# Graph transformer layer: query and skip rows made in the edge stage, output groups made in the drain

**Trace summary.** How to read it: one execution, slowest core, us unless ns; L and a number is a source line. 1 busy time by engine, 2 the same in 40 slices (tenths; PEclk the granted TensorE clock), 3 DMA queues, 4 the chain that set the end, 5 groups by cost and what they waited for, 6 DMA issues and landing times. The chain is left out here.

```text
span 2405.1 us, 59954 instructions
## 1 busy us (share of the span) xinstructions
PE 1883.3 (78%) x11541; PEld 1311.3 (55%) x11542; DVE 1896.5 (79%) x4847; ACT 1641.6 (68%) x5236; POOL 1708.3 (71%) x1755
## 2 busy tenths in 40 slices
PE   6777777877787778777777888787878777877869
PEld 2334555655565555555555555565556555555544
DVE  7767877887787878778877887788878787877866
ACT  4455776776677677767666776677667667776736
POOL 5327777777777777777777777777777777777714
PEclk9898999999999999999999999999999999999979
DMA  8866444444444444444444444444444444444428
GB/s 238 236 176 183 123 117 121 118 120 119 121 118 120 118 121 117 119 118 119 119 119 122 119 121 118 121 119 119 117 122 118 118 119 121 119 117 119 111 79 244
DMA packets 425639, 312.84 MB, mean 130 GB/s; under 512 B 280975, under 2 KB 370556, under 8 KB 425078
## 3 DMA queue, kind: packets, MB, share of 16 engines
q0 software_dynamic: 81984, 225.10, 32.8%
q1 hardware_dynamic: 343350, 85.12, 16.0%
HBM read 279.20 MB, written 34.48 MB: 130 GB/s over the span
## 5 line engine op out<-in xcount | busy, mean ns | idle before, releaser
L713 POOL DMA_INDIRECT kvr<-kv_rows,erec x1664 | 1614.4, 970 | 507.8 <-issue 494.7
L1009 PE MATMUL p_e<-we,at 128*128 128x512 f32 x832 | 483.3, 664 | 416.5 <-DVE val L844 413.2
L839 DVE TENSOR_TENSOR kvr<-kvr,p_e 128x512 f32<-128x512 f32 x416 | 283.9, 683 | 381.2 <-DMA kvr<-kv_rows,erec 248.1
L1020 PEld LDWEIGHTS p_qd<-qt,st 128*128 128x128 f32 x3328 | 428.7, 200 | 244.0 <-issue 243.3
L904 ACT ACTIVATE onehot<-iota_f,erec 128x128 f32<-128x128 f32 x1664 | 526.4, 389 | 8.6 <-DMA erec<-item_edges 8.6
L1020 PE MATMUL p_qd<-qt,st 128*128 x3328 | 489.1, 292 | 0.0
L1043 PE MATMUL p_ag<-wv,onehot 128*128 128x132 f32 x3280 | 462.7, 283 | 26.1 <-DVE acc L741 16.3
L741 DVE TENSOR_TENSOR acc<-acc,p_ag 128x132 f32 x1640 | 457.6, 279 | 32.2 <-PE p_ag L1043 22.3
L1043 PEld LDWEIGHTS p_ag<-wv,onehot 128*128 128x128 f32 x3280 | 416.3, 195 | 38.5 <-DVE acc L741 26.4
L933 ACT ACTIVATE wv<-val,ex 128x33 f32<-128x33 f32 x1664 | 394.7, 313 | 8.9 <-issue 8.9
L1009 PEld LDWEIGHTS p_e<-we,at 128*128 128x128 f32 x832 | 128.5, 194 | 497.0 <-issue 403.1
(11 more groups left out here) (147 smaller groups left out, 1297.4 us busy)
## 6 DMA issues: line engine op xcount, KB each, us to landing
kvr<-kv_rows,erec POOLq DMA_INDIRECT x1664
araw<-in_edge_attr_dram SPq DMA_DIRECT2D x1536, 16.0 KB
kv_rows<-nodes SPq DMA_DIRECT2D x13, 896.0 KB, 4.4
skip<-skip_rows SPq DMA_DIRECT2D x24, 256.0 KB, 3.4
x<-in_x_dram SPq DMA_DIRECT2D x24, 256.0 KB, 3.7
out_dram<-res SPq DMA_DIRECT2D x24, 256.0 KB, 2.7
skip_rows<-nodes SPq DMA_DIRECT2D x13, 448.0 KB, 5.7
xs<-in_x_dram SPq DMA_DIRECT2D x29, 128.0 KB, 3.4
```

What stands on the lines that cost most here:

```text
L713: nc.gpsimd.indirect_dma_start(out=kvr[:, s % SLOTS, i, :], out_offset=None, in_=kv_dram, in_offset=bass.IndirectOffsetOnAxis(ap=erec[:, j ...
L839: V.tensor_tensor(kpart, kpart, pe_, ALU.add).then_inc(k_done, 1)
L1009: T.matmul(p_e[:], at[:], we4[:].rearrange("a i c -> a (i c)"), start=True, stop=True).then_inc(e_ps, 1)
L1020: last = T.matmul(p_qd[:, i * P:(i + 1) * P], st[:, i, :], qt[:, bass.ds(blocks[i], 1), :].rearrange("p a d -> p (a d)"), start=True, stop ...
```

**Timings so far.**

| what | value |
|---|---|
| median of three runs | 2391.97 us (2388.87 to 2400.85) |
| span of the profiled execution, which is that execution's own time | 2405.1 us |
| first stage, to GpSimd's first instruction of the edge stage | 0 to 156.9 us |
| first and last gather of keys and values start at | 159.5 and 2280.2 us |
| last addition into `acc` (VectorE) ends at | 2323.4 us |
| output stage | 2323.7 to 2405.1 us |
| TensorE, VectorE, ScalarE, GpSimd busy | 78%, 79%, 68%, 71% |
| TensorE's granted clock, 2280 to 2340 us and 2340 to 2380 us | 0.74 and 1.00 |
| share of the DMA engines' time, 40 to 80 us, 1000 to 1500 us, 2360 to 2380 us | 0.94, 0.46, 0.98 |

**Reference program.**

```python
# x [12500, 128], src and dst [200000] (dst sorted), edge_attr [200000, 32], all float32 or int32
h = relu(layernorm(x))
q, k, v = h @ Wq + bq, h @ Wk + bk, h @ Wv + bv            # 4 heads of 32
e = edge_attr @ We
kj, vj = k[src] + e, v[src] + e
alpha = (q[dst] * kj).sum(per head) / sqrt(32)
ex = exp(alpha - segment_max(alpha, dst)[dst])
agg = segment_sum(vj * ex, dst) / (segment_sum(ex, dst) + 1e-16)
out = agg + (h @ Wskip + bskip)
out = out + gelu(gelu(out @ W1 + b1) @ W2 + b2)
result = x + out
```

**Patch.** The first stage multiplies by two matrices (keys, values) and keeps the transposed rows `ht` of all blocks, in the memory of `acc`. Queries and skip rows are made from them in the edge stage: four pairs of blocks ahead of its first step, and up to four pairs after each of the first 12 steps, before the sums begin; TensorE and VectorE do this work, and SyncE stores the skip rows. `acc` is cleared as `ht` is used up. The pass over the index tables' end moves from after the fourth of seven pairs of chunks to after the sixth. GpSimd's fills at the start of the edge stage move to VectorE. `output` is gone: its 25 groups run as ticks, two in each of the 13 draining steps, and what is left after them. The draining steps use two PSUM banks for the sums in place of four.

```diff
+WID = 4
+NOUT = -(-NB // WID)
+FETCH = 9
+RESB = 8
+OB = 4
+GONE = 4
...
 def index_and_nodes
-                dve.wait_ge(qkvs_ps, n + 1)
-                    pq = p_q[k % 2]
-                    V.tensor_tensor(nodes[:, ch, u, :], pq[:, 0:3 * D], bias4[:, 0:3 * D], ALU.add)
-                    V.tensor_tensor(qt[:, bass.ds(n, 1), :].rearrange("p a d -> p (a d)"), pq[:, 3 * D:NQ], bias4[:, 3 * D:NQ], ALU.add
-                                    ).then_inc(qkvs_out, 1)
+                    dve.wait_ge(kv_ps, n + 1)
+                    V.tensor_tensor(nodes[:, ch, u, :], p_k[k % 2][:, 0:NK], bkv[:], ALU.add).then_inc(kv_out, 1)
...
-                    S.activation(ht[:, k % 2, :], p_t[k % 2][:, 0:P], ACT.Relu).then_inc(ht_ready, 1)
+                    S.activation(ht[:, bass.ds(n, 1), :].rearrange("p a e -> p (a e)"), p_t[k % 2][:, 0:P], ACT.Relu).then_inc(ht_ready, 1)
...
-                    T.matmul(p_q[k % 2][:], ht[:, k % 2, :], w4[:], start=True, stop=True).then_inc(qkvs_ps, 1)
+                    T.matmul(p_k[k % 2][:, 0:NK], ht[:, n, :], wkv[:], start=True, stop=True
+                             ).then_inc(kv_ps, 1)
...
-            MID = 4
+            MID = PAIRS - 1
...
 def edges, VectorE
+            def query_and_skip_rows(until):
+                while made[0] < until:
+                    h = made[0]
+                    g, half = h // 2, h % 2
...
+                    dve.wait_ge(qs_ps, h + 1)
+                    V.tensor_tensor(qt[:, 2 * h:2 * h + 2, :], both[:, :, 0:D], bias[:, :, 0:D].broadcast_to([P, 2, D]), ALU.add)
+                    V.tensor_tensor(spare(g)[:, 2 * half:2 * half + 2, :], both[:, :, D:2 * D], bias[:, :, D:2 * D].broadcast_to([P, 2, D]),
+                                    ALU.add).then_inc(qs_done, 1)
+                    made[0] += 1
...
+            query_and_skip_rows(FIRST)
             for s in range(UNR):
...
                 step(0, s)
+                if s < LAG:
+                    query_and_skip_rows(pairs_by(s))
+                    clear(pairs_by(s))
...
+            def tick(k):
+                normalise(k)
+                finish(k - GONE)
+                skipped(k)
...
             def draining_step(turn, s):
...
+                tick(2 * s)
                 softmax(turn, s, 1)
...
+                tick(2 * s + 1)
...
             for s in range(STEPS_LEFT):
-                (step if s == GB // 2 else draining_step)(TURNS, s)
+                draining_step(TURNS, s)
+            for k in range(2 * STEPS_LEFT, NOUT + GONE):
+                tick(k)
...
 def edges, TensorE
+            def query_and_skip_rows(until):
+                while asked[0] < until:
+                    h = asked[0]
+                    wait(pe, qs_done, h - 1)
+                    for u in range(2):
+                        last = T.matmul(p_ag[h % 2][:, u * 2 * D:(u + 1) * 2 * D], ht[:, 2 * h + u, :], wqs, start=True, stop=True)
+                    last.then_inc(qs_ps, 1)
+                    asked[0] += 1
...
+            def tick(k):
+                first_layer(k - 1)
+                second_layer(k - 2)
+                rows_out(k - 3)
+                rows_in(k)
+
+            def draining_step(turn, s):
+                softmax(turn, s, 0)
+                tick(2 * s)
+                softmax(turn, s, 1)
+                sums(turn, s - LAG)
+                tick(2 * s + 1)
+                softmax(turn, s, 2)
...
-def output(nc, x, w1, b1, w2, b2, out, dram, acc, ident):
...
```

More of the change, by code:

```diff
@@ L96, in index_and_nodes @@
         xs = sb("xs", [P, 2, CB, D])
[L97 to L98 removed]
+        wkv = sb("wkv", [P, NK])
+        bkv = sb("bkv", [P, NK])
         stats = sb("stats", [P, 2, CB, 6])
@@ L149, in index_and_nodes @@
             p_t = [pb(f"p_t{i}", [P, 512]) for i in range(2)]
-            p_q = [pb(f"p_q{i}", [P, NQ]) for i in range(2)]
+            p_k = [pb(f"p_k{i}", [P, 512]) for i in range(2)]
             p_i = pb("p_i", [P, 512])
@@ L232, in _ @@
                 store_nodes(NCH - 2, 0)
+                load_weights((wq, wskip), (bq, bskip), wqs, bqs, later_in)
                 first = CB // 2
-                sp.wait_ge(qkvs_out, NB - CB + first)
                 r2 = r0 + first * P
[L236 to L243, removed]
+                sp.wait_ge(kv_out, NB - CB + first)
+                sp.dma_start(kv_dram[r0:r2, :].rearrange("(u p) d -> p u d", p=P), nodes[:, 1, 0:first, :]).then_inc(stored[1], 16)
+                sp.wait_ge(kv_out, NB)
+                sp.dma_start(kv_dram[r2:r1, :].rearrange("(u p) d -> p u d", p=P), nodes[:, 1, first:CB - 1, :]).then_inc(stored[1], 16)
+                sp.dma_start(kv_dram[r1:N, :], nodes[0:N - r1, 1, CB - 1, :]).then_inc(stored[1], 16)
+                sp.wait_ge(later_in, 64)
+                sp.wait_ge(stored[0], 16 * PAIRS)
+                sp.wait_ge(stored[1], 16 * (PAIRS - 1) + 48)
             @block.gpsimd
@@ L508, in product @@
                     pe.wait_ge(ht_ready, n + 1)
-                    wait(pe, qkvs_out, n - 1)
-                    T.matmul(p_q[k % 2][:], ht[:, k % 2, :], w4[:], start=True, stop=True).then_inc(qkvs_ps, 1)
+                    wait(pe, kv_out, n - 1)
+                    T.matmul(p_k[k % 2][:, 0:NK], ht[:, n, :], wkv[:], start=True, stop=True
+                             ).then_inc(kv_ps, 1)
                 def pair(turn):
@@ L519, in _ @@
                 pair(0)
-                with pe.Fori(1, MID) as turn:
+                for turn in range(1, MID):
                     pair(turn)
+                T.transpose(p_i[0:NC, 0:P], bf[:], ident[:]).then_inc(small_ps, 1)
                 pe.wait_ge(tables_f, 2)
@@ L546, in edges @@
     PENS = H + 1
+    PAIRS = NB // 2
+    FIRST = 4
+    SPARE = 4
     STEPS_LEFT = LAG + 1
+    OUT_FROM = 13
     with ExitStack() as ctx:
@@ L622, in behind, with sum_bank, width, final_items @@
             return (j, (s // GB + 1) % 2) if not isinstance(j, int) or 0 <= j < NBATCH else (None, None)
[L624 to L631, removed]
+        def sum_bank(i):
+            return p_ag[i // 2][:, (i % 2) * 256:(i % 2) * 256 + H * CW]
+        def width(g):
+            return min(WID, NB - g * WID) if 0 <= g < NOUT else 0
+        def final_items(g):
+            return NI if g == NOUT - 1 else NT - 1 + g * WID + width(g)
+        def fetched(g):
+            return 32 * (g // FETCH + 1) + (32 if g == NOUT - 1 else 0)
+        def stored(g):
+            return 16 * (g // RESB + 1)
+        late_rows = qt[:].rearrange("p b d -> p (b d)")
+        early_rows = kvr[:].rearrange("p s i f -> p (s i f)")
+        def rows4(flat, at):
+            return flat[:, at * WID * D:(at + 1) * WID * D].rearrange("p (u d) -> p u d", u=WID)
+        x_buf = [rows4(late_rows, 2 * k) for k in range(FETCH)]
+        skip_buf = [rows4(late_rows, 2 * k + 1) for k in range(FETCH)]
+        res = [rows4(late_rows, 2 * FETCH + k) if k < RESB // 2 else rows4(early_rows, k) for k in range(RESB)]
+        o = [rows4(early_rows, k) for k in range(OB)]
+        rest = (2 * FETCH + RESB // 2) * WID * D
+        w1s, w2s = (late_rows[:, rest + k * D:rest + (k + 1) * D] for k in range(2))
+        den = late_rows[:, rest + 2 * D:rest + 2 * D + NB * H].rearrange("p (b h) -> p b h", h=H)
+        ot = st[:].rearrange("p i e -> p (i e)")
+        h1 = araw[:].rearrange("p s i a -> p (s i a)")
+        h2 = we4[:].rearrange("p i c -> p (i c)")
+        p_o, p_1, p_2, p_3 = p_at, p_st, p_e, p_qd
         @block.sync
@@ L655, in load_pens, with groups_by, store_skip @@
                              cp_dram[bass.ds(j, 1), :, :].rearrange("a d f -> a (d f)")).then_inc(pen_in[jj], 16)
+            def groups_by(s):
+                before = pairs_by(s - 1) // 2 if s > 0 else 0
+                return range(before, PAIRS // 2 + 1 if pairs_by(s) == PAIRS else pairs_by(s) // 2) if s >= 0 else range(0)
+            def store_skip(g):
+                sp.wait_ge(qs_done, min(PAIRS, 2 * g + 2))
+                rows, r1 = 4 * g * P, (NB - 1) * P
+                if 4 * g + 4 <= NB:
+                    sp.dma_start(skip_dram[rows:rows + 4 * P, :].rearrange("(u p) d -> p u d", p=P), spare(g)).then_inc(skip_out[g % SPARE], 16)
+                else:
+                    left = NB - 4 * g
+                    sp.dma_start(skip_dram[rows:r1, :].rearrange("(u p) d -> p u d", p=P), spare(g)[:, 0:left - 1, :]).then_inc(skip_out[g % SPARE], 16)
+                    sp.dma_start(skip_dram[r1:N, :], spare(g)[0:N - r1, left - 1, :]).then_inc(skip_out[g % SPARE], 16)
             def step(turn, s, table, tile0):
@@ L669, in step @@
                     load_pens(j, jj)
+                if isinstance(turn, int) and turn == 0:
+                    for g in range(-(-NB // 4)):
+                        if g in groups_by(s - 4):
+                            store_skip(g)
                 if s % GB == 5 and not (isinstance(j, int) and j + 1 >= NBATCH):
@@ L689, in _, with move @@
                     step(turn, s, tail_dram, TAIL0)
```

(235 more changed lines are left out.)

305 lines of the change are left out of this document (72 added, 233 removed).

**Estimate beforehand.** The prediction took TensorE and VectorE handing over blocks to bound the first stage, GpSimd's pace the edge stage and TensorE the output. Terms of -30 + 14 - 18 = -34 us gave 2358 us, between 2330 and 2388.

**Effect.** Change in run time: +2.0%.

The changed kernel takes 2437.93 us (median, 2434.04 to 2449.32), the kernel before 2394.1 us in the same comparison: ratio 1.0195, 95% interval 1.0173 to 1.0217. It is slower by some 44 us, where 34 us less were forecast.

A forecast was written before the change was run, and what follows sets the result against it.

The forecast's parts named there:

- First stage, 30 us off: First stage: half the four-matrix product (about 56 us) and 40 us of VectorE additions go; waits stay, so 30 us credited.
- Early steps of some 7.5 us: First 12 edge steps: with the moved work and without sums, a step takes some 7.5 us instead of 5.07.
- GpSimd, four groups ahead, wins back 15 us: Early edge steps: GpSimd, up to four groups ahead, wins back some 15 us of about 29 us lost.
- 29 - 15 = 14 us for the early steps: First 12 edge steps: about 29 us longer, some 15 us won back, so 14 us charged.
- The end, 13 steps of 7.5 us and a tail of 5: Sums and output: run inside the drain they make some 100 us, not 118, so 18 us off.
- The way to no gain: Both ends: drain steps of 9 us, early steps of 10 give back 30 us; about 2396 us; within 0.5% had 0.12.

**Why the prediction was wrong.**

The main cause of the measured outcome is in the edge stage's first 12 steps. Query and skip rows, moved there from the first stage, made most of these steps 10.4 us long where a step had been 5.07. With the output left as a stage of its own, so that only the first stage and these steps were changed, the kernel still took 2428.3 us, 35 us more than the kernel before (some 7 of them because its gathers began later in that run). By the gathers this lost 55 us: the changed kernel started them 30.5 us sooner, but by 320 us it had started 109, the kernel before 128, and 19 gathers at 5.07 / 4 us each are 24 us. The first stage's 30.5 us don't cover that, and the end lost another 15.5 us: 55 + 15.5 - 30.5 = 40, of 44 measured; the other 4 aren't placed.

- *First stage, 30 us off, for half the product and one addition in place of two.* Right in its sum: the gathers began 30.5 us sooner. But the 30 us had no working behind it, and the product came down by 42 us (111.7 to 70.0), where half of it would be 56; that the credit hit so closely is in part luck.
- *Early steps of some 7.5 us.* This is the step that failed. The prediction shows no working for it, but 7.5 us is about what VectorE alone has to do (2.7 us of the step, 1.05 of clearing, 3.2 of additions for the moved rows), as if TensorE and VectorE worked side by side. As issued, they took turns: TensorE's products for query and skip rows (made for pairs of blocks, so called the pairs) stood behind the next step's edge terms, which wait for VectorE; VectorE's next step stood behind its additions for the pairs; and the parts added up to 10.4 us. With TensorE's pairs alone moved to the front, in 8 of the 12 steps, a step took 7.02 us and the kernel 2418.6 us, 19.3 less. So the amount was sized well, and the order was not looked at. Some 1.5 us of the 10.4 are a lower clock: in the two steps in which TensorE kept its full clock a step took 8.95 us.
- *GpSimd, four groups ahead, wins back 15 us.* Mis-sized. From step 0 to step 12 VectorE took 122.0 us against 59.9, 62 more, and 55 of it was still missing at 320 us: some 7 us came back. A lead is spent once, and GpSimd, which takes 5.07 us a group in gathers and issue alone, didn't catch up.
- *29 - 15 = 14 us for the early steps.* With the better order in 8 of the 12 steps the same reckoning is 41 - 6 = 35 us, which eats up the first stage's 30: with that order and the better one at the end together the kernel took 2406.4 us, still 11 us above the kernel before. In all 12 steps it would be some 11 us less, an estimate from the four steps that kept the old order (38.8 us, where four of 7.0 us take 28), and then about level with the kernel before. It wasn't tried, so whether the move can pay isn't shown. What stands against it is VectorE, which had 1.3 us free in a step (2.7 us of the step and 1.05 us of clearing in 5.07), where the pairs take 3.2 us.
- *The end, 13 steps of 7.5 us and a tail of 5, in place of 118 us, 18 us off.* Wrong by 33 us: from the last gather to the end 140.4 us in place of 124.9. The sum itself is 102.5 us, so 15.5 off and not 18. Two things failed. A tick took 4.18 us, as ScalarE's copy and activation (1.3 us) lay between two ticks of TensorE instead of beside one; with the next group's rows transposed in second place in TensorE's tick, the end took 124.7 us and the kernel 2423.7. And the sum began and stopped too early: the first group is normalised at 2305.5 us, 13.7 us behind the last gather, the last at 2417.0, 15.2 us before the end, and in between the last batch's softmax holds the sums up (VectorE once waits 8.1 us for a factor that ScalarE makes behind two ticks; 2.6 us of it are two loads of activation tables, of which the drain now has five of 1.28 us each and the kernel before had one).
- *The way to no gain that the prediction named, early steps of 10 us and drain steps of 9, which give back the first stage's 30 us,* came nearest (10.4 and 8.4 us), only it cost 70 us and not 30. By the prediction's own terms it would have cost some 48: 12 steps of 10 us are 59 us over, 15 of which are won back, and 13 of 9 us with the tail are 4 over 118.

What the runs leave open is why the last group's way to the end takes 12 to 15 us, and whether the better order in all 12 steps, or fewer pairs a step to fit the 1.3 us that VectorE has free, would bring a gain; neither was tried.

**What to carry to other kernels.**

Work that is moved into a loop pays where the loop has room in amount and in order: add up what each engine has free in one step, then write down the order in which each issues the old and the new work, and follow every wait once around. If the waits close a ring, the step is the sum of the ring's parts, not the busiest engine's work. Where a producer already runs at its own full pace, its lead is worth one lead in all, and not a rate.

**What the runs showed of the hardware.**

TensorE's granted clock suffered from the turns. The windows view from 145 to 225 us (length, then busy us and count of TensorE, weight loads, VectorE, ScalarE, GpSimd, then the granted clock as a share of full speed, DMA share, GB/s), first the changed kernel, then the one whose only change is that TensorE's pairs are moved to the front in 8 of the early steps:

```profile
145.00:225.00 80.00, 58.79 (x238) 43.18 (x238) 49.57 (x101) 20.50 (x55) 35.81 (x39) 0.85 0.58 156
```

```profile
145.00:225.00 80.00, 67.64 (x328) 49.57 (x328) 60.82 (x132) 27.17 (x74) 43.67 (x47) 0.94 0.73 197
```

In two of the changed kernel's steps, from 178 to 199 us, TensorE idles 2.5 to 2.6 us and then takes 2.05 us for edge terms that take 1.12 in the other kernel, and 1.54 to 1.63 us for queries that take 1.09: the lower level of 1.2 GHz for part of the step, some 1.4 us of the 3.4 us between a step of 10.4 us and one of 7.0. The Trainium skill, "TensorE: Matmul & The Clock Gate", Part 1, gives 1.2 GHz as the clock of an idle TensorE, half that of a busy one; the trace agrees in eight of the ten early steps in which TensorE waits for VectorE's addition. In the other two, after waits of 2.64 and 2.18 us, the edge terms took 1.10 us, so the clock hadn't fallen, and just these two steps took 8.95 us. So a ring can cost more than its waits. Where another engine sets the pace, a low clock need not cost anything: the kernel before had 0.78 from 160 to 200 us and 0.80 from 200 to 225, in steps of some 5 us that mostly waited for gathers.

VectorE and GpSimd got in each other's way in the ticks. The changed kernel's timelines, VectorE's, then GpSimd's:

```profile
2367.34 0.69 DVE L940 TENSOR_TENSOR kvr<-acc,qt 128x512 f32<-128x512 f32 x1
...
2369.15 0.72 DVE L837 TENSOR_TENSOR acc<-acc,p_ag 128x132 f32 x2
2369.79 1.34 DVE L940 TENSOR_TENSOR kvr<-acc,qt 128x512 f32<-128x512 f32 x1
```

```profile
2369.31 1.27 POOL L816 TENSOR_TENSOR kvr<-kvr,qt 128x512 f32<-128x512 f32 x1 [2.90 <-DVE kvr L950]
```

The same instruction takes 0.69 us alone, and 1.34 us when it starts while GpSimd's addition runs (2369.31 to 2370.58); the addition with one operand in PSUM (L837) isn't held up. In the kernel before its counterpart never took over 0.69 us: there it mostly started first, and GpSimd's addition paid, with 1.65 us (median) where it takes 1.26 alone. The Trainium skill, "SBUF — State Buffer", section "SBUF: two separate sides", says that a VectorE operation with two SBUF inputs and a GpSimd one that reads SBUF exclude each other, the later waiting for the earlier to end; the trace agrees, at about 0.65 us for VectorE and 0.4 us for GpSimd in such a meeting.
